# A transformer layer's feed-forward staggered by one tile more, its weights loaded during the attention, projection and norm joined

## What was changed

Four things. Buffers for Wp, bp, w_gate and w_up are taken outside the attention, and their loads are issued in the attention's block, right after the load of head 1's keys; w_down's load is issued at the start of the projection. The projection and the norm share one block. In the feed-forward TensorE's order for a step is gate(t + 1), turn(t - 1), up(t + 1), contract(t - 1), where it was gate(t + 1), up(t + 1), turn(t), contract(t); ScalarE's is gate(t + 1), copies of turned t - 1, absolute values of t + 1. VectorE adds tile t - 2 to x where it added t - 1. No buffer of the feed-forward is added.

```diff
 # phase_attention
             sp.wait_ge(zeros_ready, 1)
             load_head(sp, K[1], k_dram, 1, head_in[1])
+            wp, bp, wg, wu = weights
+            wp_in, wg_in, wu_in = loaded
+            sp.dma_start(wp[:], dram["Wp"].rearrange("(k p) n -> p k n", p=P)).then_inc(wp_in, 16)
+            sp.dma_start(bp[:], dram["bp"].partition_broadcast(P)).then_inc(wp_in, 16)
+            sp.dma_start(wg[:], dram["w_gate"].rearrange("(k p) n -> p k n", p=P)).then_inc(wg_in, 16)
+            sp.dma_start(wu[:], dram["w_up"].rearrange("(k p) n -> p k n", p=P)).then_inc(wu_in, 16)
             sp.wait_ge(const_ready, 1)
 # phase_project_and_feed, first block
+        xnT = sb("xn3T", [P, KD, TOK])
         with ExitStack() as inner:
+            norm = Norm(nc, inner, sem, "ln3", x_sb, ident)
...
-                sp.dma_start(wp[:], dram["Wp"].rearrange("(k p) n -> p k n", p=P)).then_inc(wp_in, 16)
-                sp.dma_start(bp[:], dram["bp"].partition_broadcast(P)).then_inc(wp_in, 16)
+                sp.dma_start(wd[:], dram["w_down"].rearrange("(k p) n -> p k n", p=P)).then_inc(wd_in, 16)
...
                     project(t)
+                norm.tensor(pe)
...
                     last.then_inc(attT_ready, 1)
+                norm.scalar(act, xnT)
...
+                dve.wait_ge(y_step, NT)
                 norm.vector(dve)
-        (the second block, with the loads of wg, wu and wd, is gone)
 # feed-forward, TensorE
-            expand(0)
-            for t in range(NT):
+            gate(0)
+            up(0)
+            for t in range(NT + 1):
                 if t + 1 < NT:
-                    expand(t + 1)
-                turn(t)
-                contract(t)
+                    gate(t + 1)
+                if t > 0:
+                    turn(t - 1)
+                if t + 1 < NT:
+                    up(t + 1)
+                if t > 0:
+                    contract(t - 1)
 # ScalarE
             gate(0)
             size(0)
-            for t in range(NT):
+            for t in range(NT + 1):
                 if t + 1 < NT:
                     gate(t + 1)
+                if t > 0:
+                    keep_turned(t - 1)
+                if t + 1 < NT:
                     size(t + 1)
-                keep_turned(t)
 # VectorE
                 choose(t)
                 if t + 1 < NT:
                     multiply(t + 1)
-                if t > 0:
-                    add(t - 1)
+                if t > 1:
+                    add(t - 2)
+            add(NT - 2)
             add(NT - 1)
```

More of the change, by code:

```diff
@@ L1260, in _ @@
             each_head(body)
+F = 1024
+FC = F // P
+FH = F // 512
 CTX = 1601
@@ L1785, in load_head, with phase_attention @@
     sp.dma_start(K[0:KR], k_dram[h * KR:(h + 1) * KR, :]).then_inc(done, 16)
-def phase_attention(nc, sem, consts, Q3T, sq_all, Vq, K0, k0_in, k_dram, att):
+def phase_attention(nc, sem, consts, Q3T, sq_all, Vq, K0, k0_in, weights, loaded, k_dram, att, dram):
     with ExitStack() as ctx:
@@ L2085, in _, with phase_project_and_feed @@
             nc.vector.tensor_tensor(heads, heads, total[:].unsqueeze(3).broadcast_to([P, NH, NT, HD]), ALU.mult)
-F = 1024
-FC = F // P
-FH = F // 512
 GRP = 4
-def phase_project_and_feed(nc, sem, x_sb, consts, att, sv_col, dram):
+def phase_project_and_feed(nc, sem, x_sb, consts, att, sv_col, weights, loaded, dram):
     with ExitStack() as ctx:
@@ L2100, in phase_project_and_feed @@
         ident = consts[:, C_IDENT:C_IDENT + P]
-        wp = sb("wp", [P, KD, D])
-        bp = sb("bp", [P, D])
+        wp, bp, wg, wu = weights
+        wp_in, wg_in, wu_in = loaded
+        wd = sb("wd", [P, FC, D])
+        wd_in = sem("wd_in")
         attT = [sb(f"attT{i}", [P, KD, P]) for i in range(2)]
-        wp_in, at_full, attT_ready = sem("wp_in"), sem("p_at_full"), sem("attT_ready")
+        at_full, attT_ready = sem("p_at_full"), sem("attT_ready")
         bp_added = sem("bp_added")
         y_full, y_step = sem("y_full"), sem("y_step")
+        xnT = sb("xn3T", [P, KD, TOK])
         with ExitStack() as inner:
+            norm = Norm(nc, inner, sem, "ln3", x_sb, ident)
             at_ps = [inner.enter_context(nc.psum_tensor(f"at_ps{i}", [P, 2 * KD, P], F32)) for i in range(2)]
@@ L2219, in _, with expand, gate, up @@
             pe.wait_ge(wd_in, 16)
-            def expand(t):
-                for w, ps, full, read in ((wg, g_ps, g_full, sg_ready), (wu, u_ps, u_full, h_ready)):
-                    for f in range(FH):
-                        if t > 0:
[L2225 to L2229, removed]
+            def expand(t, w, ps, full, read):
+                for f in range(FH):
+                    if t > 0:
+                        pe.wait_ge(read, FH * (t - 1) + f + 1)
+                    for k in range(KD):
+                        last = nc.tensor.matmul(ps[f][:], xnT[:, k, t * P:(t + 1) * P],
+                                                w[:, k, f * 512:(f + 1) * 512], start=(k == 0), stop=(k == KD - 1))
+                    last.then_inc(full, 1)
+            def gate(t):
+                expand(t, wg, g_ps, g_full, sg_ready)
+            def up(t):
+                expand(t, wu, u_ps, u_full, h_ready)
             def turn(t):
@@ L2349, in rest_of_layer @@
         sv_col = sb("sv_col", [P, KD])
+        weights = sb("wp", [P, KD, D]), sb("bp", [P, D]), sb("wg", [P, KD, F]), sb("wu", [P, KD, F])
+        loaded = tuple(sem(n) for n in ("wp_in", "wg_in", "wu_in"))
         with ExitStack() as attn:
@@ L2363, in rest_of_layer @@
                 phase_keys_values(nc, sem, consts, Vq, K0, wkv, bkv, cx, wkv_in, cx_in, k0_in, sv_col, k_dram, dram)
-            phase_attention(nc, sem, consts, Q3T, sq_all, Vq, K0, k0_in, k_dram, att)
-        phase_project_and_feed(nc, sem, x_sb, consts, att, sv_col, dram)
+            phase_attention(nc, sem, consts, Q3T, sq_all, Vq, K0, k0_in, weights, loaded, k_dram, att, dram)
+        phase_project_and_feed(nc, sem, x_sb, consts, att, sv_col, weights, loaded, dram)
 _INS = ["x", "ctx_2048", "L0_attn_W_qkvz", "L0_attn_W_ba", "L0_attn_conv_weight", "L0_attn_A_log", "L0_attn_dt_bias",
```

## The program it belongs to

```python
x = x + gated_delta_rule(layernorm(x), ...)
x = x + xattn(layernorm(x), ctx, Wq, bq, Wkv, bkv, Wp, bp)   # 16 heads, 6404 keys, ends in out @ Wp + bp
n = layernorm(x)
h = silu(n @ w_gate) * (n @ w_up)                            # 256 -> 1024
g = h.reshape(B, S, 1024 // 4, 4)                            # of every 4, keep the 2 largest by |h|
_, idx = top_k(abs(g), 2)
mask = (pos == idx[..., 0:1]) | (pos == idx[..., 1:2])
x = x + (g * mask).reshape(B, S, 1024) @ w_down              # 1024 -> 256
```

## Baseline

| what | value |
|---|---|
| time, median of 3 (lowest to highest) | 2751.51 us (2748.59 to 2754.99) |
| profiled execution: time / span | 2747.62 us / 2745.8 us |
| busy share of the span: PE, DVE, ACT, POOL | 90%, 81%, 69%, 24% |
| attention block, from its first memset to its last multiply | 1506.1 to 2595.8 us |
| projection, norm, feed-forward begin at | 2596.0, 2611.5, 2621.2 us |
| one tile of the feed-forward, window 2664.5 to 2678.0 us | 13.50 us: PE busy 11.49, DVE 9.90, ACT 3.21, granted clock 1.00 |

### Profiler output for the unedited kernel

How to read it: one execution, slowest core, us unless ns; L and a number is a source line. 1 busy time by engine, 2 the same in 40 slices (tenths; PEclk the granted TensorE clock), 3 DMA queues, 4 the chain that set the end, 5 groups by cost and what they waited for, 6 DMA issues and landing times. The chain is left out here.

```text
span 2745.8 us, 57237 instructions
## 1 busy us (share of the span) xinstructions
PE 2467.5 (90%) x21361; PEld 1681.7 (61%) x21552; DVE 2229.1 (81%) x4517; ACT 1906.0 (69%) x4308; POOL 672.6 (24%) x966
## 2 busy tenths in 40 slices
PE   5899999999999999997785899999988999999777
PEld 3688887888888888786442444444444444444444
DVE  4577777776677777776798999999999999999666
ACT  4566555565556655552565899999999999999722
POOL 2445545445444554532364000000000000000000
PEclk9999999999999999998997999999999999999889
DMA  2001011110010101101242799999999999999710
GB/s 53 15 22 24 23 24 24 23 22 20 13 25 22 24 23 24 24 9 33 50 117 69 158 201 199 201 199 204 198 197 195 196 198 205 199 197 200 151 50 12
DMA packets 926283, 263.88 MB, mean 96 GB/s; under 512 B 882484, under 2 KB 920120, under 8 KB 925240
## 3 DMA queue, kind: packets, MB, share of 16 engines
q1 hardware_dynamic: 926008, 260.21, 46.6%
HBM read 43.72 MB, written 15.08 MB: 21 GB/s over the span
## 5 line engine op out<-in xcount | busy, mean ns | idle before, releaser
L2027 DVE TENSOR_REDUCE gmax<-a_ps 128x1 f32<-128x512 f32 (+1 forms) x1664 | 1003.6, 661 | 15.2 <-PE a_ps L1920 7.4
L1998 ACT ACTIVATE prob<-e_ps,bias,sq_all 128x1024 int16<-128x1024 f32 (+1 forms) x896 | 981.5, 1096 | 40.4 <-PE e_ps L1930 40.1
L1930 PE MATMUL e_ps<-K,Q3T 128*128 128x512 bf16 (+1 forms) x1601 | 483.7, 374 | 86.5 <-ACT prob L1998 57.6
L1920 PE MATMUL a_ps<-K,Q3T 128*128 128x512 bf16 (+1 forms) x1536 | 510.9, 374 | 25.3 <-DVE ln L2056 22.7
L919 DVE SCALAR_TENSOR_TENSOR conv<-raw,cw,conv 128x1024 f32<-128x1024 f32 x192 | 285.4, 1487 | 60.5 <-ACT conv L745 58.6
L1930 PEld LDWEIGHTS e_ps<-K,Q3T 128*128 128x128 bf16 x1664 | 126.1, 97 | 285.0 <-ACT prob L1998 232.0
L1946 PEld LDWEIGHTS o_ps<-Vq,pT 128*128 128x128 f16 (+1 forms) x6528 | 227.1, 96 | 97.8 <-DMA pT<-prob 22.3
L1920 PEld LDWEIGHTS a_ps<-K,Q3T 128*128 128x128 bf16 x1664 | 151.1, 97 | 165.5 <-DVE gmax L2027 36.8
L1946 PE MATMUL o_ps<-Vq,pT 128*128 128x16 bf16 (+1 forms) x6528 | 232.6, 170 | 12.3 <-DMA pT<-prob 11.4
L437 PE MATMUL pj<-xnT,wk 128*128 128x512 f32 x512 | 237.1, 602 | 1.1 <-PEq L75 0.9
L744 ACT COPY raw<-pj 128x512 f32<-128x512 f32 x128 | 74.8, 585 | 211.4 <-PE pj L437 211.4
(11 more groups left out here) (254 smaller groups left out, 4558.2 us busy)
## 6 DMA issues: line engine op xcount, KB each, us to landing
wk<-in_L_attn_W_qkvz SPq DMA_DIRECT2D x16, 768.0 KB, 4.5
K<-k_parts SPq DMA_DIRECT2D x16, 600.4 KB, 7.0
k_parts<-k3T SPq DMA_DIRECT2D x25, 384.0 KB, 4.3
cx<-in_ctx SPq DMA_DIRECT2D x25, 256.0 KB, 4.3
pT<-prob SPq DMA_TRANSPOSE x384, 3.9
wo<-in_L_attn_W_out SPq DMA_DIRECT2D x16, 256.0 KB, 2.7
lane_n_dram<-NT SPq DMA_DIRECT2D x256, 8.0 KB, 1.5
lane_n<-lane_n_dram SPq DMA_DIRECT2D x16, 128.0 KB, 2.0
```

Of the source, the lines that this page charges most:

```text
L1920: nc.tensor.matmul(a_ps[(i % UNITS + k) % ARING][:, 0:ga(k).stop - ga(k).start], Q3T[:, which(j, i), t * P:(t + 1) * P], K[hp][:, ga(k)], ...
L1930: last = nc.tensor.matmul(e_ps[(i + k) % 2][:, s - lo:e - lo], Q3T[:, which(j, i), t * P:(t + 1) * P], K[hp][:, s:e], start=True, stop=True)
L1998: nc.scalar.activation(prob[parity(i)][:, ge(k)], e_ps[(i + k) % 2][:, 0:ge(k).stop - ge(k).start], ACT.Exp, bias=bias[parity(i)][:, 0:1], ...
L2027: nc.vector.tensor_reduce(gmax[parity(i)][:, k:k + 1], a_ps[(i % UNITS + k) % ARING][:, 0:ga(k).stop - ga(k).start], AX_X, ALU.max).then_i ...
```

## Expected

The prediction took VectorE's chain, 10.85 us a turn, to bound the feed-forward's end. Its terms, 16.8 + 4.0 + about 0.3 for the clock, gave 21 us off, 2730.5 us, range 2725.5 to 2737.

## Timing with the edit

The edit saved 0.93% of the run time.

The kernel after takes 2723.15 us (median; 2720.88 to 2728.60), the kernel before beside it 2750.67 us (2748.59 to 2754.99). The ratio is 0.9907, 95% interval 0.9893 to 0.9920: 22 to 29 us faster. Forecast were 2730.5 us and a range of 2725.5 to 2737. The profiled execution of after has a span of 2721.6 us, 24.2 less than the 2745.8 of before.

A forecast was written before the change was run, and what follows sets the result against it.

The forecast's parts named there:

- TensorE starts with products in hand: Feed-forward loop: TensorE, at 11.5 us a tile, starts with products in hand and is not caught before the last tile.
- VectorE's turn is 10.85 us: Feed-forward loop: VectorE's chain takes 10.85 us a tile; seven turns fall from 92.8 to 76 us, a gain of 16.8.
- 8.23, 1.06, 0.05 and 1.45 us: VectorE's turn for a tile: choosing 8.23 us, absolute values 1.06, handing over 0.05, two multiplications about 1.45.
- The copies run under the up products, so TensorE need not wait: Feed-forward loop: copies of turned h, waited for 2.01 us a tile, are covered; TensorE could go at 11.5 us.
- Ahead of the feed-forward: Projection to first gate product: about 2.6 us of idle time, 0.3 from the joined block, 1.1 before gate products; 4.0 off.
- The clock's gain: First gate products: a shorter pause may raise TensorE's clock earlier, 0 to 2 us, put at about 0.3 in the sum.
- The attention: Attention: the 2.4 MB of loads put into it count for nothing, at most 1 us.
- its 10.4 us: End of the span: the 10.4 us following the last choice stay.

## Looking back

### Why the prediction was right in direction and short in size

**The main cause.** The seven turns of the feed-forward's loop fell from 92.8 to 74.5 us, 13.26 to 10.64 us a turn, because the turning and contraction of a tile were put one tile later. With the feed-forward's new order alone, nothing else changed, seven turns took 74.3 us and the kernel 2727.1 us against 2750.3 us. Before, TensorE set the pace: 11.46 us of products, then 2.01 us in which it waited for the copies of the turned h, and VectorE waited for TensorE's up products. With a tile of lag TensorE needs only h that was chosen long ago, and the pace falls to VectorE's own ring of choice, two multiplications and absolute values. That this ring sets the end now is shown by making the absolute values twice: the turn grew by 0.90 us, and the second of the two started 0.96 us behind the first. TensorE's own turn is 11.19 us, longer than the ring. As the prediction said, TensorE starts with products in hand and is not caught in eight tiles: the last up products were ready 3.3 us before VectorE took them. From these 3.3 us and the 0.55 lost in each turn, an estimate is that it would be caught after some six tiles more; no run here shows it.

**"VectorE's turn is 10.85 us": the term of the sum that failed; right mechanism, size off.** Measured 10.64, so the loop gave 18.3 us, 1.5 more than the 16.8 forecast. The terms given for the turn, 8.23, 1.06, 0.05 and 1.45 us, add up to 10.79. The two multiplications were put at 1.45 us; not held up, the second ends 1.2 us behind the choice. The choosing takes 8.33 us, not 8.23. The trace of before had the pace in one piece: its second choice waited for no product, and ends at 2650.95 + 2.25 = 2653.20, 10.59 us after the first at 2642.61:

```profile
2650.95 2.25 DVE L2325 SCALAR_TENSOR_TENSOR h<-wins,h 128x256 f32<-128x256 f32 x4
```

**"The copies run under the up products, so TensorE need not wait": true in the trace, but not what the gain needs.** With the tile of lag but without the up products between, the kernel took 2724.9 us, the same as the whole change. Of the 2.01 us only 0.73 us were the copies; 1.28 us were the next tile's absolute values ahead of them on ScalarE. With the lag these are done long before the turned h comes. Exchanging just these two on ScalarE in the kernel before took the wait to 0.73 us, TensorE's turn to 12.19 us and 6.6 us off the time.

With the lag but without the up products between, TensorE's turn is 12.19 us too, yet the loop took 77.0 us and not 92.8. From its first contraction to the last up products, before has five turns of 13.47 us and one slow contraction (1.4 us more), that kernel only four turns of 12.19, since one turning and contraction fewer stand ahead of the last tile: 20.0 us less. Of these 2.6 us go back at the beginning, where up products come ahead of the first contraction, and 1.6 at the end, where the last multiplication also waits for a turning; 15.8 are left. The up products between bring the loop from 77.0 to 74.5 us, and gave it back at the end in the execution profiled, where TensorE, idle 3.57 us before the last choice ended, did its last products at the lower of its two clock levels (granted clock 0.72 in the last 10.6 us).

Putting the up products between without the lag was even slower than before, by 7 to 16 us: next multiplication, up products, turning and choice then form one ring, 16.0 us in the mean.

**Ahead of the feed-forward: right.** The projection was to wait no longer for its weights, the joined block and the shorter wait ahead of the gate products were to give the rest: forecast 4.0 us, measured 3.8 in the whole change, 4.2 with the loads and the joined block alone. The clock's gain, put at about 0.3 us, was 0.8 to the end of the first choice. These two parts alone took 3.6 to 9.6 us off the time. **The attention: right.** The loads moved into it were counted as free. The added 2.4 MB cost nothing that can be seen; its length was 1088.1 to 1092.1 us with them and 1090.0 to 1092.3 without.

**The sum and its range: what is known of the miss.** The forecast, 2730.5 us, was 7.4 us too high, and the range ended 5 us below it, at 2725.5. Of the 24.2 us between the two spans the sum had 16.8 + 4.0 + 0.3 = 21.1. The missing 3.1 us are 1.5 of VectorE's turn, 1.5 ahead of the projection, in the attention and what runs before it, where the sum had nothing, and 0.1 elsewhere. The 1.5 ahead of the projection are luck as far as the profiles tell: each of these two untouched stretches differs by more than 4 us from profile to profile. The other 4 us lie between the profiled executions and the medians. The sum was read in an execution of before of 2747.62 us and taken off a median of 2751.51, while after's profiled execution, 2723.35 us, lay 0.2 above its median. What made the other executions of before slower is in no trace and stays open.

The range allowed for errors of the terms and hardly for this scatter. The clock adds to it: the first eight gate products took 3.67 to 6.65 us in kernels with the same products there, and the stretch behind the last choice 8.1 to 12.1 us in the eight profiles, where the forecast let its 10.4 us stand.

### What to carry to other kernels

Where an engine's queue holds work that waits for another engine's answer, put that work one tile later, before thinking of what to lay over the wait; then the pace is the longest ring of waits, and it can be read in one turn of the timeline in which nothing else held it up. Ask also how many turns there are: an engine with a longer turn than the ring does not set the end while it lives on products in hand, as TensorE did here for eight tiles. Read a wait together with what the releasing engine did just before: here more than half of a "wait for the copies" was another instruction ahead of them in ScalarE's queue, and exchanging two steps of the old kernel took 6.6 us off. Give a forecast of a small gain a range that holds the scatter of the untouched part as well.

### What the runs showed of the hardware

TensorE's clock went to the lower level (1.2 GHz) behind pauses of 2 to 3.6 us at places, and not at others of the same length. Behind a pause of 3.30 us the eight up products took 5.29 us, behind 3.29 us one turn later 3.60; in both cases the turning directly behind the pause still ran at the higher level (1.09 to 1.10 us), so the fall came when the engine was at work again. In two kernels with the same loop the contraction before the last took 5.41 us behind a pause of 2.15 us, and 3.72 us behind one of 2.14. The first of these left TensorE a pause of only 1.88 us before its last turning, and its last contraction took 3.72 us; the second left it 3.57 us, and the last contraction took 5.29.

The Trainium skill's page "TensorE: Matmul & The Clock Gate", section "What's actually happening", says that "the default state is throttled, and activity releases the throttle", and that the same kernel can show different numbers of slow products from run to run. The traces here agree as far as they go: five kernels that are the same up to the first eight gate products took 3.67, 5.23, 5.30, 5.54 and 5.76 us for them, against 3.60 at full clock, one profile each.

One effect was not expected: some 7 us added to a loop and its start could hardly be seen in the total time of one execution, because TensorE's clock made projection and norm, the first gate products and the end some 6 us shorter there than in the execution compared with.
